# GpSimd's row sends in two halves around the next dispatch power, and image rounds without a loop

### What does this kernel compute?

```python
xf = layernorm(t).reshape(N, D)                       # N = 8192 tokens of 128
topk_vals, topk_idx = top_k(softmax(xf @ gate_w.T), 2)
pos = cumsum(onehot(topk_idx), axis=0)[...] - 1       # place in the expert's queue
keep = pos < C                                        # capacity 1280
buf = zeros(E, C + 1, D).at[flat_e, pos_safe].set(xf[token_ids])
h = gelu(einsum('ecd,edf->ecf', buf[:, :C], w1) + b1)
expert_out = einsum('ecf,efd->ecd', h, w2) + b2       # weighted, gathered, added to t
```

### Which lines change?

GpSimd's 16 sends of an image become two calls of eight: the first four tiles at the old place, the other four in the next round, after the next image's dispatch power. xr stays one buffer; the slot numbers get two. The image rounds are written out, so waits are on constants, and the extra semaphore increment (`stood`) is left out beside them. VectorE waits for the sends before it writes into xr.

```diff
@@ STEPS
     ("nibble", "last", 1), ("dispatch", "norm", 0), ("attend", "exp", 2), ("dispatch", "power", 0),
+    ("scatter", "second", -1),
...
-    ("gate", "offsets", 1), ("gate", "tent", 1), ("attend", "v", 3), ("scatter", "send", 0),
+    ("gate", "offsets", 1), ("gate", "tent", 1), ("attend", "v", 3), ("scatter", "first", 0),
...
-def image_loop(eng, walk, begin_round=None, end_round=None):
...
-    with eng.Fori(1, B - DEPTH) as i:
...
+def image_loop(walk):
+    for i in range(-DEPTH, B + 1):
         for stage, step, ahead in STEPS:
-            if not isinstance(i, int) or 0 <= i + ahead < B:
+            if 0 <= i + ahead < B:
                 walk(stage, step, i + ahead)
...
-        slot = sb("slot", [P, 2, TI], U32)
+        slot = [sb(f"slot{i}", [P, 2, TI], U32) for i in range(2)]
...
             eng.wait_ge(s[name], value)
-            eng.sem_inc(s["stood"], 1)
+            if not isinstance(value, int):
+                eng.sem_inc(s["stood"], 1)
...
-            def scatter(b):
-
-                wait_alone(pool, "slots_ready", b + 1)
-                for j in range(TI):
+            def scatter(b, half):
+
+                pool.wait_ge(s["slots_ready"], b + 1)
+                for j in range(half * HT, (half + 1) * HT):
...
+                    used(dve, "scattered", 16 * KTOP * TI * b)
                     dve.tensor_copy(xr[:, :, I1C], rank[:, 0, :])
```

More of the change, by code:

```diff
@@ L78 @@
 DEPTH = max(ahead for _, _, ahead in STEPS)
-IMAGE_LINKS, EXPERT_LINKS, SUM_LINKS = 49, 5, 1
-def image_loop(eng, walk, begin_round=None, end_round=None):
-    def round_of(i):
+EXPERT_LINKS, SUM_LINKS = 5, 1
+def image_loop(walk):
+    for i in range(-DEPTH, B + 1):
         for stage, step, ahead in STEPS:
-            if not isinstance(i, int) or 0 <= i + ahead < B:
+            if 0 <= i + ahead < B:
                 walk(stage, step, i + ahead)
-    for i in range(-DEPTH, 1):
-        round_of(i)
-    with eng.Fori(1, B - DEPTH) as i:
[L96 to L102, removed]
 def first_apart(eng, n, body):
@@ L451, in power @@
                 pool.tensor_tensor(sh[:], nm[:], rs[:], ALU.mult).then_inc(s["shift_" + which], 1)
-            def scatter(b):
-                wait_alone(pool, "slots_ready", b + 1)
-                for j in range(TI):
+            def scatter(b, half):
+                pool.wait_ge(s["slots_ready"], b + 1)
+                for j in range(half * HT, (half + 1) * HT):
                     for k in range(KTOP):
                         pool.indirect_dma_start(
-                            out=slots_d.ap(), out_offset=bass.IndirectOffsetOnAxis(ap=slot[:, k, j:j + 1], axis=0),
+                            out=slots_d.ap(), out_offset=bass.IndirectOffsetOnAxis(ap=slot[b % 2][:, k, j:j + 1], axis=0),
                             in_=xr[:, j, :], in_offset=None, bounds_check=E * CAP - 1, oob_is_err=False,
@@ L515, in walk @@
                 elif stage == "scatter":
-                    if isinstance(b, int) and b == 0:
+                    if b == 0 and step == "first":
                         pool.wait_ge(s["slots_empty"], 16 * E)
-                    scatter(b)
-            image_loop(pool, walk)
+                    scatter(b, int(step == "second"))
+            image_loop(walk)
             pool.wait_ge(s["cleared"], 16 * KTOP * B)
@@ L653, in _ @@
             STAGES = {"window": window, "attend": attend, "nibble": nibble, "gate": gate, "dispatch": dispatch}
-            image_loop(act, lambda stage, step, b: stage in STAGES and STAGES[stage](step, b))
+            image_loop(lambda stage, step, b: stage in STAGES and STAGES[stage](step, b))
             def gelus(i):
@@ L833, in _ @@
             STAGES = {"attend": attend, "nibble": nibble, "gate": gate, "dispatch": dispatch}
-            image_loop(pe, lambda stage, step, b: stage in STAGES and STAGES[stage](step, b))
+            image_loop(lambda stage, step, b: stage in STAGES and STAGES[stage](step, b))
             QS = 2 * len(CHUNKS)
@@ L1122, in dispatch @@
                     link(dve.tensor_tensor(slotf[:], slotf[:], posk[:], ALU.add))
-                    dve.tensor_tensor(slot[:], slotf[:], drop[:], ALU.add).then_inc(s["slots_ready"], 1)
+                    dve.tensor_tensor(slot[b % 2][:], slotf[:], drop[:], ALU.add).then_inc(s["slots_ready"], 1)
             STAGES = {"attend": attend, "nibble": nibble, "gate": gate, "dispatch": dispatch}
[L1126 to L1138, removed]
+            image_loop(lambda stage, step, b: stage in STAGES and STAGES[stage](step, b))
             before_experts = chain[0]
```

### What did one profiled run look like?

The page is one execution under the profiler, slowest core; times in us unless marked ns, Lnnn a source line. Parts: engine busy times, 40 slices in busy tenths (PEclk is TensorE's granted clock), DMA queues, the critical chain, the costliest instruction groups (busy, mean ns, idle before and its releaser), DMA issues. The chain is left out here.

```text
span 662.3 us, 9726 instructions
## 1 busy us (share of the span) xinstructions
PE 451.6 (68%) x2612; PEld 351.0 (53%) x2612; DVE 332.7 (50%) x1350; ACT 303.1 (46%) x754; POOL 279.0 (42%) x308
## 2 busy tenths in 40 slices
PE   2628678795886857959955650300999999999153
PEld 2514656664665556647642450200677788787142
DVE  3252758876886866776847444020223332322174
ACT  3436576856748737648563230200434334334023
POOL 6020212375383571762734717245055554454500
PEclk9868687687775876966766565555899999999665
DMA  2089500011020130100000000001133223321397
GB/s 85 2 313 411 208 1 32 2 54 44 19 79 0 37 124 0 45 20 7 31 5 6 7 1 10 2 1 64 59 113 101 81 77 101 108 68 33 107 396 293
DMA packets 23577, 52.18 MB, mean 79 GB/s; under 512 B 6481, under 2 KB 11683, under 8 KB 23544
## 3 DMA queue, kind: packets, MB, share of 16 engines
q1 hardware_dynamic: 15736, 36.91, 15.5%
q0 software_dynamic: 6656, 10.69, 4.9%
q10 hardware_dynamic: 1152, 4.19, 1.6%
HBM read 23.11 MB, written 31.88 MB: 83 GB/s over the span
## 5 line engine op out<-in xcount | busy, mean ns | idle before, releaser
L458 POOL DMA_INDIRECT slots<-xr,slot x128 | 131.5, 1027 | 139.4 <-DVE slot L1123 92.4
L529 POOL DMA_INDIRECT pair<-yo,dest x80 | 78.2, 978 | 86.6 <-DVE yo L1174 44.5
L663 ACT ACTIVATE he<-fb,b1c 128x512 f32<-128x512 f32 (+1 forms) x48 | 29.1, 616 | 78.2 <-PE fb L859 78.2
L711 PE MATMUL gx<-ident,xr 128*128 128x128 f32 x64 | 16.7, 412 | 65.6 <-ACT xr L557 59.4
L711 PE MATMUL fa<-ident,xn 128*128 128x128 f32 x96 | 23.4, 400 | 45.6 <-ACT xn L557 22.4
L557 ACT ACTIVATE xr<-T,dsh,drs 128x128 f32<-128x128 f32 (+1 forms) x64 | 25.5, 480 | 53.9 <-POOL dsh L451 48.0
L614 ACT ACTIVATE h<-md 82x512 f32<-82x512 f32 x64 | 36.1, 588 | 26.5 <-PE md L783 26.3
L711 PEld LDWEIGHTS gx<-ident,xr 128*128 128x128 f32 x64 | 10.9, 207 | 70.1 <-ACT xr L557 34.3
L788 PEld LDWEIGHTS md<-w3n,h 82*128 82x128 f32 x256 | 39.8, 248 | 13.2 <-ACT h L614 13.2
L788 PE MATMUL md<-w3n,h 82*128 82x2 f32 x256 | 40.5, 293 | 5.5 <-ACT h L614 5.5
L711 PEld LDWEIGHTS fa<-ident,xn 128*128 128x128 f32 x96 | 16.1, 202 | 51.1 <-ACT xn L557 23.1
(11 more groups left out here) (217 smaller groups left out, 1013.8 us busy)
## 6 DMA issues: line engine op xcount, KB each, us to landing
pair<-zero SPq DMA_DIRECT2D x16, 512.0 KB, 9.8
slots<-empty SPq DMA_DIRECT2D x8, 660.0 KB, 8.3
g<-slots SPq DMA_DIRECT2D x8, 660.0 KB, 5.3
xin<-in_x SPq DMA_DIRECT2D x8, 512.0 KB, 3.4
w<-in_w SPq DMA_DIRECT2D x16, 256.0 KB, 3.1
slots<-xr,slot POOLq DMA_INDIRECT x128
out<-xin ACTq DMA_DIRECT2D x4, 512.0 KB, 5.1
out<-xfT ACTq DMA_DIRECT2D x4, 512.0 KB, 4.4
```

Of the source, the lines that this page charges most:

```text
L458: pool.indirect_dma_start(out=slots_d.ap(), out_offset=bass.IndirectOffsetOnAxis(ap=slot[:, k, j:j + 1], axis=0), in_=xr[:, j, :], in_offs ...
L529: pool.indirect_dma_start(out=pair_d.ap(), out_offset=bass.IndirectOffsetOnAxis(ap=dest[par][:, t:t + 1], axis=0), in_=yo[par][:, t, :], i ...
L663: act.activation(he[q % 2][:, f, 0:n], first_ps[f][:, 0:n], ACT.Gelu, bias=b1c[:, bass.ds((2 * i + par) * FC + f, 1)]).then_inc(s["gelu_do ...
L711: last = pe.transpose(bank[:, t * P:(t + 1) * P], src(t), ident[:])
```

### How fast was the old version?

| | |
|---|---|
| time, 3 runs | 665.07, 669.51, 672.85 us (median 669.51) |
| span of the profiled execution | 662.3 us (the page gives no other time of it) |
| busy: PE, DVE, ACT, POOL | 451.6, 332.7, 303.1, 279.0 us |
| mean granted TensorE clock | 0.750 |
| 128 sends to slots on POOL (L458) | 131.5 us busy, mean 1.027 us |
| ACT idle before the xr scale (L557), until POOL's dsh | 48.0 us in 6 waits |
| POOL idle before the sends, until DVE's slot | 92.4 us in 7 waits |

### What was expected?

The prediction took the image ring (16 sends, xr refill, routing, next sends) as the bound, the refill needing all sends landed and dsh. Sum: 669.5 + 19 - 12 = 676.5 us; predicted 676 us, range 662 to 688.

### What happened to the run time?

Change in run time: +1.8%.

| | before | after |
|---|---|---|
| median of 4 runs each | 667.29 us (664.34 to 672.85) | 678.73 us (677.46 to 680.51) |
| span of the profiled execution | 662.3 us | 676.7 us |
| refill of xr for the first image starts at | 111.39 us | 109.95 us |
| refill of xr for the last image starts at | 418.64 us | 433.59 us |

The ratio is 1.0183 with a 95% interval of 1.0123 to 1.0243: the kernel became slower by some 8 to 16 us. By the two traces the whole loss lies between the first and the last refill of xr, 307.25 us before and 323.64 after (16.4 us more); ahead of it 1.4 us were gained.

The account below looks back on a forecast made before the run.

Parts of the forecast that it names:

- Waiting for the variance: GpSimd between the two halves: eight sends end after 10.0 us, dvar comes after 12.0, so it waits about 2 us.
- Power in the ring, and the landing: First send to refill: power 2.1 us, eight sends 10.3, landing 1.5 to 2.1; about 26.2 us against 23.5.
- An earlier variance by writing out: VectorE's dvar in written-out rounds: comes earlier, cutting GpSimd's new wait by perhaps 0.8 us a round, about 5.5 us.
- Writing out the loop, 6.5 us: Scale to first send: 19.3 us in unlooped round 0, 20.9 looped; 1.6 us saved in four rounds makes 6.5 us.
- The forecast's way to 661 us: Looped rounds: constant waits shorten every hop, some 3 us a round, landing about 1 us; faster by over 1%: 0.19.
- the lost part: First send to refill: 2.7 us later in each of seven rounds, +19 us.
- the regained part: Written-out rounds: 6.5 us from scale to first send plus about 5.5 us from earlier dvar, 12 us in all.

### Why the direction was right, and which terms of the sum were off

**The main cause.** The change splits the sends but keeps one row buffer, and ScalarE refills it only when all 16 sends have landed. So whatever GpSimd does between the halves lengthens the ring of steps (sends, refill, routing, next sends) that sets each round. With all 16 sends put back into one call and the rounds left written out, the kernel took 661.61 us against 678.73 with the split, and the stretch from an image's first send to the refill fell from 185.9 us over seven rounds to 166.2, where it was before (166.5). Of the 19.4 us lost there, some 10.5 are GpSimd's wait for the variance between the halves; the rest is mainly that its power -1/2 of the variance, which used to run while the last sends landed, now stands ahead of the last sends, so that their landing comes on top. With a second row buffer and the same split the kernel took 627.34 us.

**Waiting for the variance: right.** The forecast was that GpSimd, done with eight sends after 10 us, would wait some 2 us for a variance that comes after 12. In five of the seven rounds it waited 1.86 to 1.88 us, in the last two 0.60. With the split after five tiles, where the variance is already there in six of seven rounds, the stretch from first send to refill was 10.5 us shorter over the seven, and the kernel took 669.26 us.

**Power in the ring, and the landing: right in sum, off in both parts.** The stretch from first send to refill was put at 26.2 us and measured 24.4 to 27.9, 26.6 on average; before it averaged 23.8. The landing was estimated at 1.5 to 2.1 us and took 1.1 to 1.6; the second eight sends were put at 10.3 us from the end of power and took 10.5 to 11.6, since the first starts 0.43 us late and some take 1.2 to 1.8 us. That the two errors partly cancel is luck. A send's row in the trace ends before its data has landed: the last send's row ends at 249.50, and the refill, released by the landing, starts at 251.12. The Trainium skill, Perfetto Trace Analysis, section DMA Instruction — SWDGE (GPSIMD), says the same: the profiler's end is that of the descriptors' making, not of the movement.

**An earlier variance by writing out: wrong.** A gain of 0.8 us a round, about 5.5 us, was subtracted for it, and no row of the kernel before stood behind that figure. The variance came 12.0 to 12.6 us after the first send in rounds 0 to 4, where it had come after 12.0 to 12.7. Nothing was gained there.

**Writing out the loop, 6.5 us: the step that failed.** The forecast compared round 0, which never was in the loop (19.3 us from refill to next first send), with a looped round (20.9 us) and put the 1.6 us down to the loop. But the changed kernel, which has no loop, takes 18.77 us in round 0 and 20.37 in rounds 1 to 4: the 1.6 us are still there. The difference is TensorE's clock. In the kernel before, TensorE's timeline shows the same transposes and the same logits product in round 0 and in round 2:

```profile
114.62 0.66 PE L711 MATMUL gx<-ident,xr 128*128 128x128 f32 x4 [0.63 <-ACT xr L557]
...
117.40 1.95 PE L817 MATMUL gx<-gateT,xfT 128*128 128x8 f32 x16 [0.69 <-ACT xfT L648]
...
202.45 1.08 PE L711 MATMUL gx<-ident,xr 128*128 128x128 f32 x4 [5.94 <-ACT xr L557]
...
206.09 3.58 PE L817 MATMUL gx<-gateT,xfT 128*128 128x8 f32 x16 [0.69 <-ACT xfT L648]
```

The windows by stage of the same kernel (busy us and count of each engine, then the granted clock) say why:

```profile
114.60:119.40 4.80, 3.27 (x24) 2.70 (x24) 4.47 (x27) 4.05 (x10) 2.59 (x3) 1.00 0.01 2
...
202.50:209.70 7.20, 5.74 (x25) 4.97 (x26) 2.53 (x18) 5.38 (x14) 2.57 (x4) 0.50 0.00 0
```

In round 0 TensorE had waited 0.63 us for the refill and ran at a granted clock of 1.00 (2.4 GHz); in round 2 it had waited 5.94 us and ran at 0.50 (1.2 GHz). The Trainium skill, TensorE: Matmul & The Clock Gate, section What's actually happening, says that the engine is throttled by default and that activity releases it; the trace agrees, with the two durations of the same transposes above. VectorE's timeline shows that the whole difference lies there: it copies the logits 9.23 us after the start of the refill in round 0 and 10.82 us after it in round 2, having waited for the product, and from that copy to the first send both rounds take 10.09 us.

```profile
120.62 0.22 DVE L1093 COPY logit<-gx 128x64 f32<-128x64 f32 x1
...
209.70 0.23 DVE L1093 COPY logit<-gx 128x64 f32<-128x64 f32 x1 [3.71 <-PE gx L817]
```

So writing out is worth 0.5 to 0.7 us of that stretch in each of rounds 1 to 4, 2.3 us in all instead of 6.5, and with all sends in one call it is worth 4 us in the whole kernel (661.61 against 665.66). Round 0, never looped, gained 0.2 us of the stretch there too, and 0.55 in the changed kernel, so part of this may be the semaphore increments left out with the loop; the two weren't tried apart. The forecast's way to 661 us, in which constant waits shorten the scattering as well, didn't come about either: with the rounds written out and one call, the stretch from first send to refill stayed at 166.2 us.

**The sum.** Forecast: 19 us lost less 12 regained, 676 us; measured 678.73. In the traces 19.4 us were lost between first send and refill, with the variance as it really came, and 2.5 regained between refill and next send and 2.0 ahead of the first send: 14.9 us net. So the lost part was well sized and the regained part 7.5 us too large. That the time came within 3 us all the same is partly luck: the medians lie 11.4 us apart and the two profiled executions 14.4, and the forecast counted from 669.5 us, the median of three runs, where a fourth brought it down to 667.29. The loss was forecast at 7 us and came to 11.4.

### What carries over to other kernels?

Splitting a row of sends lets a waiting engine's operand come earlier, but it pays only if the buffer behind it is freed earlier too: look for every condition of the next step, and ask which comes last once the one you shorten is gone. Here power was ready 8.5 us earlier after the first send (14.7 against 23.2 us) and the refill began 2.7 us later, while a second buffer brought 627.34 us with the very same split. Whether the second buffer alone, without the split, would do as well wasn't tried. The Trainium skill's page Trainium Kernel Development and Optimization, section Best Practices, asks for double buffers so that DMA and compute overlap, and this kernel agrees. And before a difference between two rounds is put down to code, compare the granted clock of both.

### What did the runs show that was not expected?

A wait for the refill comes with a slower TensorE behind it. In the changed kernel TensorE waited 8.99 us for image 3's refill, and four transposes then took 1.12 us and the logits product 3.58, at a granted clock of 0.50. With two row buffers it waited 0.43 us ahead of the same transposes, and they and the product ran at a granted clock of 1.00. These are TensorE's rows of that kernel:

```profile
233.30 0.66 PE L699 MATMUL gx<-ident,xr 128*128 128x128 f32 x4 [0.43 <-ACT xr L545]
...
236.08 1.95 PE L805 MATMUL gx<-gateT,xfT 128*128 128x8 f32 x16 [0.69 <-ACT xfT L636]
```

That alone doesn't shorten the ring: from that refill to the next first send it took 21.75 us, where the changed kernel took 20.37, as ScalarE, and VectorE behind it, then waited for GpSimd's powers behind the second half of the sends.

Some sends of GpSimd are longer beside VectorE's additions into T: in the changed kernel the send at 232.24 us took 1.76 us and those right before it 0.97, while VectorE added y to T from 231.94 to 233.17. The send at 184.32 us, beside the same addition of the image before, took 1.76 us as well. Work on 1,024 columns isn't enough: the send at 230.97, beside the operation that makes y (230.70 to 231.91), took 0.97. That one reads an operand from PSUM, TensorE's result memory; most of the longer sends lie beside additions with all operands in SBUF. In that trace all 17 sends that started during one of VectorE's 512- or 1,024-column operations with an operand in PSUM took 0.97 to 0.98 us, and 12 of the 13 that started during an addition of y or yn to T took 1.02 to 1.82, the longer the more of the addition was left. No run moved the additions away from the sends, so the cause is read from the traces alone.
